# Keys of an attention kernel: from direct tile-to-tile runs to a pass through scratch, issued by SyncE alone

**Profiler page.** The page is one execution under the profiler, slowest core; times in us unless marked ns, Lnnn a source line. Parts: engine busy times, 40 slices in busy tenths (PEclk is TensorE's granted clock), DMA queues, the critical chain, the costliest instruction groups (busy, mean ns, idle before and its releaser), DMA issues. The chain is left out here.

```text
span 126.7 us, 5476 instructions
## 1 busy us (share of the span) xinstructions
PE 106.5 (84%) x2328; PEld 76.9 (61%) x2328; DVE 84.8 (67%) x144; ACT 73.5 (58%) x119; POOL 79.6 (63%) x98
## 2 busy tenths in 40 slices
PE   0589999889576867589499999999999999999990
PEld 0555534334435353448085897888879888877860
DVE  5785587997977436999753992985966347335441
ACT  7933323661919924944399597895995685730000
POOL 8606992899217099604940994949999939558400
PEclk9999999999999999999999999999999999999999
DMA  4999747999999969844995799999399994969983
GB/s 103 343 412 420 319 100 107 123 233 224 193 205 192 206 153 264 279 100 127 289 298 125 210 243 313 179 243 321 87 323 366 270 325 167 312 219 254 375 346 134
DMA packets 25019, 30.11 MB, mean 238 GB/s; under 512 B 2736, under 2 KB 19888, under 8 KB 25008
## 3 DMA queue, kind: packets, MB, share of 16 engines
q1 hardware_dynamic: 19728, 23.75, 64.1%
q0 software_dynamic: 1536, 4.33, 14.8%
q10 hardware_dynamic: 3744, 1.90, 7.0%
HBM read 8.73 MB, written 7.86 MB: 131 GB/s over the span
## 5 line engine op out<-in xcount | busy, mean ns | idle before, releaser
L311 PE MATMUL proj<-xs,wT 128*128 128x512 f32 x64 | 32.5, 643 | 1.6 <-ACT kT L662 1.2
L592 POOL COPY k_turn<-k_flat 128x1024 f32<-128x1024 f32 x8 | 16.1, 2015 | 13.2 <-DMA k_flat<-kT 13.2
L346 PEld LDWEIGHTS banks<-v_quad,a_stat 128*32 128x32 f32 x1024 | 15.8, 108 | 13.6 <-ACT a_stat L686 11.4
L346 PE MATMUL banks<-v_quad,a_stat 128*32 128x68 f32 x1024 | 18.5, 223 | 5.3 <-ACT a_stat L686 4.1
L662 ACT ACTIVATE kT<-proj,par,demod 128x256 f32<-128x256 f32 x32 | 15.9, 564 | 10.3 <-PE proj L311 8.0
L311 PEld LDWEIGHTS proj<-xs,wT 128*128 128x128 f32 x64 | 12.1, 205 | 14.6 <-issue 14.6
L529 DVE RECIPROCAL inv_sum<-banks 128x32 f32<-128x32 f32 x16 | 5.7, 355 | 22.4 <-PE banks L346 22.4
L330 PE MATMUL score<-k_quad,k_side 128*32 128x64 f32 x1024 | 17.6, 219 | 3.4 <-issue 3.4
L686 ACT ACTIVATE a_stat<-banks,par 128x512 f32<-128x512 f32 x16 | 10.1, 684 | 16.4 <-PE banks L336 11.3
L611 POOL TENSOR_TENSOR wo<-wT,style 128x256 f32<-128x256 f32 x32 | 19.2, 630 | 0.5 <-PE proj L319 0.4
L319 PE MATMUL proj<-xs,wo 128*128 128x256 f32 x80 | 18.6, 381 | 0.0
(11 more groups left out here) (41 smaller groups left out, 115.9 us busy)
## 6 DMA issues: line engine op xcount, KB each, us to landing
xT<-x_in SPq DMA_DIRECT2D x8, 512.0 KB, 6.9
o_scratch<-mixed SPq DMA_DIRECT2D x7, 512.0 KB, 6.3
y<-xT SPq DMA_DIRECT2D x7, 512.0 KB, 5.2
k_flat<-kT SPq DMA_DIRECT2D x43, 64.0 KB, 3.6
v_quad<-v_flat SPq DMA_DIRECT2D x16, 136.0 KB, 5.4
v_quad<-v_flat POOLq DMA_DIRECT2D x16, 136.0 KB, 4.9
k_quad<-k_turn SPq DMA_DIRECT2D x16, 128.0 KB, 6.0
k_quad<-k_turn POOLq DMA_DIRECT2D x16, 128.0 KB, 5.1
```

What stands on the lines that cost most here:

```text
L311: last = pe.matmul(proj[c][:], wT[:, 0, i, c * P:(c + 1) * P], xs[:, n, i], start=(i == 0), stop=(i == CH - 1))
L346: last = pe.matmul(mix[STRIP * strip:STRIP * (strip + 1), b, m * QUADS * DE:(m + 1) * QUADS * DE], a_stat[:, beta, call].rearrange("p t h ...
L592: pool.tensor_copy(k_turn[u % 2][:], k_flat[u % CBUF][:].rearrange("p h r -> p r h")).then_inc(k_turn_ready, 1)
```

**Starting point.**

| | before |
|---|---|
| Median of three runs | 129.65 us |
| The profiled execution, its own time | 128.76 us |
| Span in the profile of that execution | 126.7 us |
| PE busy | 106.5 us (84%) |
| DVE / ACT / POOL busy | 84.8 / 73.5 / 79.6 us |
| Queue q1 (SyncE): MB, share of 16 DMA engines | 23.75, 64.1% |
| Queue q10 (ScalarE): MB, share | 1.90, 7.0% |
| DMA issues `k_flat<-kT` | 43 by SyncE, 21 by ScalarE |
| TensorE's granted clock | 0.999 of full speed |

**Task.**

```python
def modulated_linear(x, s, aff_w, aff_b, w, b):
    style = s @ aff_w.T + aff_b
    w_mod = w[None, :, :] * style[:, None, :]
    demod = jax.lax.rsqrt(jnp.sum(w_mod * w_mod, axis=2) + EPS)
    w_mod = w_mod * demod[:, :, None]
    return jnp.einsum('bni,boi->bno', x, w_mod) + b

kx = modulated_linear(x, s, k_aff_w, k_aff_b, k_w, k_b).reshape(B, N, H, D)   # 16, 256, 16, 16
q = k = v = kx
scores = jnp.einsum('bnhd,bnjd->bnhj', q, k) / math.sqrt(D)
A = jax.nn.softmax(scores, axis=-1)
out = jnp.einsum('bnhj,bnjd->bnhd', A, v).reshape(B, N, F)
out = modulated_linear(out, s, o_aff_w, o_aff_b, o_w, o_b)
return x + out
```

**Patch.** Units 0 and 1 still go directly from `kT` to `k_flat`; of unit 0 ScalarE still issues the last three runs, of unit 1 SyncE now issues all eight. Units 2 to 7 are stored by one 512 KB DMA to `k_scratch` in device memory and loaded by another 512 KB DMA into `k_flat`, all by SyncE. What frees `kT` for reuse is now the store (from unit 2 on).

```diff
-ACT_RUNS = (3, 3, 3, 3, 3, 2, 2, 2)
+DIRECT = 2
+ACT_RUNS = 3
+    k_scratch = nc.dram_tensor("k_scratch", (UNITS, GROUPS, DIM, HEADS, RUN), fp32, kind="Internal").ap()
+        k_stored = [sem(f"k_stored{u}") for u in range(UNITS)]
         def wait_o_free(queue, u):
             if u == 1:
-                queue.wait_ge(k_flat_loaded[UNITS - LATE], 16 * GROUPS)
+                wait_k_moved(queue, UNITS - LATE)
...
-        def move_k(queue, u, groups):
+        def wait_evacuated(queue, u):
             for c in range(CH):
                 queue.wait_ge(proj_read[c], u + 1)
+
+        def move_k(queue, u, groups):
+            wait_evacuated(queue, u)
+            for g in groups:
+                queue.dma_start(k_flat[u % CBUF][DIM * g:DIM * (g + 1)].rearrange("p h r -> p (h r)"),
+                                kT[:, u % KBUF, g].rearrange("p c r -> p (c r)")).then_inc(k_flat_loaded[u], 16)
+
+        def store_k(queue, u):
+            wait_evacuated(queue, u)
+            queue.dma_start(k_scratch[u].rearrange("g d (e c) r -> (d e) g (c r)", c=CH),
+                            kT[:, u % KBUF].rearrange("p g c r -> p g (c r)")).then_inc(k_stored[u], 16)
+
+        def load_k_flat(queue, u):
+            queue.wait_ge(k_stored[u], 16)
             if u >= CBUF:
                 queue.wait_ge(k_turn_ready, u - CBUF + 1)
                 queue.wait_ge(v_flat_ready, u - CBUF + 1)
-            for g in groups:
-                queue.dma_start(k_flat[u % CBUF][DIM * g:DIM * (g + 1)].rearrange("p h r -> p (h r)"),
-                                kT[:, u % KBUF, g].rearrange("p c r -> p (c r)")).then_inc(k_flat_loaded[u], 16)
+            queue.dma_start(k_flat[u % CBUF][:].rearrange("p h r -> p (h r)"),
+                            k_scratch[u].rearrange("g d h r -> (g d) (h r)")).then_inc(k_flat_loaded[u], 16)
+
+        def wait_k_flat(engine, u):
+            engine.wait_ge(k_flat_loaded[u], 16 * GROUPS if u < DIRECT else 16)
+
+        def wait_k_moved(engine, u):
+            if u < DIRECT:
+                wait_k_flat(engine, u)
+            else:
+                engine.wait_ge(k_stored[u], 16)
...
-            move_k(sp, 0, range(GROUPS - ACT_RUNS[0]))
-            for u in range(1, UNITS - LATE):
-                move_k(sp, u, range(GROUPS - ACT_RUNS[u]))
-                if u - 1 < NBUF:
-                    load_k_quad(sp, u - 1, LOWER, k_lower_loaded)
-                    load_v_quad(sp, u - 1, LOWER, v_lower_loaded)
-            load_k_quad(sp, NBUF, LOWER, k_lower_loaded)
+            move_k(sp, 0, range(GROUPS - ACT_RUNS))
+            move_k(sp, 1, range(GROUPS))
+            load_k_quad(sp, 0, LOWER, k_lower_loaded)
+            load_v_quad(sp, 0, LOWER, v_lower_loaded)
+            store_k(sp, 2)
+            store_k(sp, 3)
+            load_k_flat(sp, 2)
+            load_k_quad(sp, 1, LOWER, k_lower_loaded)
+            load_v_quad(sp, 1, LOWER, v_lower_loaded)
+            store_k(sp, 4)
+            load_k_flat(sp, 3)
+            load_k_quad(sp, 2, LOWER, k_lower_loaded)
             for u in range(LAST):
...
                 if u + NBUF + 1 < UNITS:
                     load_k_quad(sp, u + NBUF + 1, LOWER, k_lower_loaded)
+                if u + UNITS - LATE - 1 < UNITS:
+                    load_k_flat(sp, u + UNITS - LATE - 1)
                 if u < LATE:
-                    move_k(sp, UNITS - LATE + u, range(GROUPS - ACT_RUNS[UNITS - LATE + u]))
+                    store_k(sp, UNITS - LATE + u)
...
-                move_last_runs(u)
+                if u == 0:
+                    move_k(act, 0, range(GROUPS - ACT_RUNS, GROUPS))
...
                     evacuate_k(UNITS - LATE + step // 2, step % 2)
-                    if step % 2 == 1:
-                        move_last_runs(UNITS - LATE + step // 2)
```

More of the change, by code:

```diff
@@ L506, in turn_v @@
             def turn_v(u):
-                dve.wait_ge(k_flat_loaded[u], 16 * GROUPS)
+                wait_k_flat(dve, u)
                 if u > 1:
@@ L587, in turn_k @@
             def turn_k(u):
-                pool.wait_ge(k_flat_loaded[u], 16 * GROUPS)
+                wait_k_flat(pool, u)
                 if u > 1:
@@ L646, in fill @@
                 return act.activation(tile, zero[:].to_broadcast([P, size]), ACT.Copy)
-            def move_last_runs(u):
-                move_k(act, u, range(GROUPS - ACT_RUNS[u], GROUPS))
             def roots(m):
@@ L657, in evacuate_k @@
                 if u >= KBUF:
-                    act.wait_ge(k_flat_loaded[u - KBUF], 16 * GROUPS)
+                    wait_k_moved(act, u - KBUF)
                 k_groups = kT[:, u % KBUF, :, c].rearrange("p (q b) r -> p b q r", b=BPU)
```

**Forecast.** The prediction took TensorE to bound the kernel from about 77 us on, its matmuls following without a gap. Its terms summed as 129.65 - 3 + 1.5 + 3 = 131.2 us, range 127.6 to 135.0 us.

**Outcome.** New time over old: 1.0523, so slower.

| | before | after |
|---|---|---|
| Median of the runs | 130.04 us (4 runs) | 137.50 us (4 runs) |
| Ratio to before, 95% interval | | 1.0523 (1.0361 to 1.0686) |
| The profiled execution, its own time | 128.76 us | 136.04 us |
| Span in that profile | 126.7 us | 134.1 us |
| PE busy | 106.5 us | 107.8 us |

The kernel became 5.2% slower. Some executions of either kernel are disturbed by a few microseconds; the medians hold all of them, the ratios leave the disturbed ones out.

What follows compares the result with a forecast made beforehand.

Steps and rivals of the forecast that it cites:

- The gain, 3 us: TensorE's waits for ScalarE, which no longer issues most key runs: 2.00 us plus about 1 us, 3 us off.
- 2.00 us at one place: TensorE's wait before the value product at 63.49 us, for ScalarE's copy of the turned attention: all 2.00 us counted as saved.
- about 1 us in the next units: The same TensorE wait before the value product in the following units: about 1 us more saved.
- The early cost, 1 to 2 us: SyncE holds the second unit's key quads behind the load waiting for the third unit's store: 1 to 2 us, part hidden.
- The late loss, 3 us: Late keys, 6 us at GpSimd's copy, 4 us at its adds, delay ScalarE, then TensorE: 3 us or so with TensorE earlier.
- the other way: Loads land in 4 us, GpSimd's idle time absorbs the slip: about 127.4 us; faster by over 1% had chance 0.30.

**Why the prediction was right in direction and far too small.**

**The main cause.** The keys of the last units reach `k_flat` too late, and GpSimd, which runs its program in order, holds back the output adds and the scaling of the output weights behind its copies of these keys; ScalarE and then TensorE wait for that. The copy of the last unit's keys slipped by 5.7 us, and with it TensorE's projection with the weights that are scaled behind this copy; TensorE's clock had fallen by then, which added 1.8 us to that projection, and the two make up the 7.5 us by which TensorE was behind from there to the end. Moving those two pieces of GpSimd's work ahead of the copy, with the keys as late as ever (copied at 79.47 and 92.08 us in the execution that was profiled), brought the kernel from 5.2% slower than before to 0.4% slower (interval -0.1 to 0.9%), 129.86 us. Sending only the last three units through scratch lost 6.0%; sending them directly and units 2 to 4 through scratch lost 2.3% (interval 0.7 to 3.8%), without the wait for the weights.

**What bounds the kernel.** The prediction said that TensorE works without a gap from 77 us on, so that a later wait lengthens the run. Right: from the eleventh step on it's 36.3 us before and 36.2 us now, and the two steps in front of it took 20.25 us in place of 8.95 us.

**The gain, 3 us.** Freed from issuing key runs, ScalarE should no longer make TensorE wait: 2.00 us at one place and about 1 us in the next units. At that place the mechanism held: the step in front of it took 4.29 us in place of 6.36 us. The later steps gained 0.3 us, not 1 us. TensorE's lead at the ninth step, 3.8 us, came near the 3 us partly by luck: 1.5 us of it stood already one step before that place, where gaps of 1.4 and 1.8 us in the kernel before, for which the profile names no releaser, were missing. And freeing ScalarE by giving its runs to SyncE is no gain at all: with all runs of units 1 to 7 given to SyncE, without scratch, that step again took 4.29 us, but sixteen runs held SyncE for 14.11 us, the keys came later still and the kernel took 138.34 us.

**The early cost, 1 to 2 us.** SyncE was said to hold back the second unit's key quads behind the third unit's load, which waits for the store. It did, and the size was right at that place: the quads were issued at 33.48 in place of 31.73 us, and TensorE's scores of that unit began at 41.54 in place of 40.38 us, 1.2 us later, after 3.38 us of idling in place of 0.25 us. By the ninth step TensorE led all the same, so this cost is not what made the result.

**The late loss, 3 us: the term that failed.** The chain was named rightly: the load stands behind the key quads in SyncE's order, GpSimd's copy slips, its adds slip, ScalarE and TensorE wait. But the prediction let the lateness shrink on its way: 6 us at the copy of unit 6, 4 us at the adds because GpSimd had 1.90 us idle, 3 us because TensorE runs ahead. It grew instead: 4.8 us at the copy of unit 6, 5.7 us at the copy of unit 7 and at the work behind it, and 11.3 us in the two steps of TensorE, its lead of 3.8 us included. What was mis-sized or left out:

- The load was taken to land in 5.3 us, as another 512 KB load did before; it took 7.3 us in the median, and 7.7 us for units 6 and 7 (for unit 6 issued at 70.96 us, copied from 78.75 us). The DMA engines moved more in that stretch, 306 GB/s between 60 and 80 us where it was 243 GB/s before; that this made the load longer isn't shown. The Trainium skill, "SBUF — State Buffer", section "The DMA setup-cost knee", would put a 512 KB transfer at about 3.2 us, an estimate from its fit of 2 us and 436 GB/s; the store and the load here took more than twice that, and the measurement decides.
- The lateness was handed on, where GpSimd's idle time was counted on to absorb it. The key quads of unit 6 waited for its late copy, the load of unit 7 waited behind these quads, and so the 1.90 us of idling in front of the copy of unit 7 became 4.58 us. With the load and the store moved to the front of SyncE's loop, the two copies came 3.8 and 4.6 us earlier, the wait for the output weights fell from 4.09 to 0.36 us, and the kernel took 130.20 and 131.46 us.
- SyncE's order did move along with a TensorE that is ahead: the key quads in front of the load were issued 2.55 us earlier (69.60 in place of 72.15 us). That didn't shrink the loss, because a TensorE 3.8 us ahead also wanted the results 3.8 us earlier: its lead was used up by waiting.
- Only the adds were followed behind the late copy. The scaling of the output weights stands there too, and TensorE waited 4.09 us for it directly; before, the weights were ready 0.15 us ahead of their use.
- The clock was taken to stay. Behind the gaps of 1.23 and 2.94 us it fell to about half (0.54 and 0.52 of full speed between 87 and 98 us). Matmuls of the second step took 2.9 us longer, 1.8 us of it in the projection behind the last gap.

**The range** ended at 135.0 us because it was set around a late loss of 3 us. The 127.4 us of the other way, where only the freed ScalarE counts, doesn't follow from the terms either: with the 3 us alone it would be 126.65 us.

**What to carry to other kernels.**

Follow a late arrival through everything that stands behind its consumer in that engine's program, not only through what reads the data: here the copy of the keys was hardly what TensorE waited for; what stood behind the copy was. Freeing one engine also lets TensorE ask for its inputs earlier: here it was 3.8 us ahead, and a gain of that kind is lost as soon as something behind it is late in absolute time. Look, too, whether idle time in front of a piece of work is really slack: the 1.90 us in front of the last copy absorbed nothing, because that copy's input became later still. And if a wait can't be shortened, moving independent work in front of it in program order may be enough: here moving two such pieces gave back nearly the whole 5%.

**What the runs showed of the hardware.**

VectorE's scaling of the inputs took 1.48 us for four instructions at 31 us in the changed kernel and 3.41 us at 49 us while GpSimd added and issued transfers. The later one took 4.00 us in the kernel before and 5.53 us with SyncE's loop reordered, where GpSimd's copy of unit 4 (at 50.60 and 52.70 us) fell into it; in the latter TensorE then waited 3.35 us behind VectorE. The Trainium skill, "SBUF — State Buffer", section "SBUF: two separate sides", says that VectorE and GpSimd share one pair of ports, which a GpSimd instruction, or a VectorE instruction in a two-port mode or, against GpSimd's reads, with two inputs in SBUF, holds for its whole length while the other is blocked. The trace agrees in direction (1.48 against 5.53 us), though no run here takes GpSimd's work away alone, and none shows in which mode VectorE ran.

Some gaps in TensorE's scores lie inside a run of 64 matmuls, where no semaphore stands, 1.4 and 1.8 us before and up to 3.51 us with only units 2 to 4 through scratch. The profile names no releaser for them, and none of these runs explains them.
